# Layer-norm statistics of one stage moved from VectorE to ScalarE, with GpSimd's factors moved behind the remainders

## The edit

ScalarE sums the tile with its accumulator (`ln1_total`), GpSimd makes the negative mean, ScalarE squares the tile less its mean and sums the squares (`ln1_squares`), and GpSimd makes the factor and the offset from these. VectorE's `ln1_stats` goes. On GpSimd the negative mean takes the factors' place ahead of the remainders, and the factors follow the remainders. On ScalarE the sum stands after the first copy of the recurrence's result, the squares after the third silu, and `ln1_normal` after the square of the second normalisation's tile. Two semaphores more carry the order.

```diff
                 sp.wait_ge(ln1_t, nth(sp, ln1_t, later(n, -2)))
             sp.dma_start(xa[:, n[1] % 2, :], tile_of(xt, n)).then_inc(xa_in[n[1] % 2], 16)
 
-        def ln1_stats(dve, n):
-            dve.wait_ge(xa_in[n[1] % 2], came(dve, n, 2))
+        def ln1_total(act, n):
+
+            act.wait_ge(xa_in[n[1] % 2], came(act, n, 2))
             if past(later(n, -1)):
 
-                dve.wait_ge(ln1_p, nth(dve, ln1_p, later(n, -1)))
-            nc.vector.bn_stats(st1[:, 0:6], xa[:, n[1] % 2, :]).then_inc(ln1_v, 1)
-            aggregate(dve, st1, ln1_v, count(ln1_v, n, 1))
+                act.wait_ge(ln1_mean, nth(act, ln1_mean, later(n, -1)))
+            nc.scalar.activation(sqx[:, :], xa[:, n[1] % 2, :], ACT.Identity, accum_out=st1[:, 0:1]).then_inc(ln1_sum, 1)
+
+        def ln1_negative_mean(pool, n):
+            pool.wait_ge(ln1_sum, nth(pool, ln1_sum, n))
+            if past(later(n, -1)):
+
+                pool.wait_ge(ln1_p, nth(pool, ln1_p, later(n, -1)))
+            nc.gpsimd.tensor_scalar(st1[:, 10:11], st1[:, 0:1], -1.0 / H, None, ALU.mult).then_inc(ln1_mean, 1)
+
+        def ln1_squares(act, n):
+            act.wait_ge(ln1_mean, nth(act, ln1_mean, n))
+            if past(later(n, -1)):
+
+                act.wait_ge(ln1_p, nth(act, ln1_p, later(n, -1)))
+            nc.scalar.activation(sqx[:, :], xa[:, n[1] % 2, :], ACT.Square, bias=st1[:, 10:11],
+                                 accum_out=st1[:, 7:8]).then_inc(ln1_sq, 1)
 
         def ln1_factors(pool, n):
-            pool.wait_ge(ln1_v, nth(pool, ln1_v, n))
+            pool.wait_ge(ln1_sq, nth(pool, ln1_sq, n))
             if past(later(n, -1)):
 
                 pool.wait_ge(ln1_s, nth(pool, ln1_s, later(n, -1)))
-            norm_factors(pool, st1, ln1_p, lambda k: count(ln1_p, n, k))
+            nc.gpsimd.tensor_scalar(st1[:, 8:9], st1[:, 7:8], 1.0 / H, EPS, ALU.mult, ALU.add).then_inc(ln1_p, 1)
+            pool.wait_ge(ln1_p, reg(pool, count(ln1_p, n, 1)))
+            nc.gpsimd.tensor_tensor(st1[:, 9:10], st1[:, 8:9], mhalf[:, :], ALU.pow).then_inc(ln1_p, 1)
+            pool.wait_ge(ln1_p, reg(pool, count(ln1_p, n, 2)))
+            nc.gpsimd.tensor_tensor(st1[:, 11:12], st1[:, 9:10], st1[:, 10:11], ALU.mult).then_inc(ln1_p, 1)
 
         def ln1_normal(act, n):
             act.wait_ge(ln1_p, nth(act, ln1_p, n))
...
                             pool.wait_ge(wd_v, reg(pool, wd_done(r, m, 1)))
                             scale_parts(pool, NBH, m, SW, wd_p, lambda k: r * 6 + (3 * m + k))
                 down_scales(0, KC // 2)
+                ln1_negative_mean(pool, (0, 0))
                 ln1_factors(pool, (0, 0))
                 down_scales(KC // 2, KC)
...
                                            bank16[1 + n][:, 0:2 * (z - a) * P].rearrange("p (i a n) -> p i a n", a=2, n=P)
                                            ).then_inc(wd_c, 1)
                 down_columns(0, KC // 2)
+                ln1_total(act, (0, 0))
+                ln1_squares(act, (0, 0))
                 ln1_normal(act, (0, 0))
                 down_columns(KC // 2, KC)
...
                                          lambda k: wd_done(r, m, k), *((None, None) if m == 0 else (dn_tmp, dn_grid)),
                                          lambda: dve.wait_ge(wd_p, r * 6 + (3 * m + 3)))
                 quantise_down(0, KC // 2)
-                ln1_stats(dve, (0, 0))
                 quantise_down(KC // 2, KC)
 
             @block.tensor
...
                         nc.gpsimd.tensor_tensor(rw[:, cp, 1, oc:oc + 2, :], th[:, :, :], rw[:, cp, 0, oc:oc + 2, :],
                                                 ALU.subtract).then_inc(rwl_p, 1)
                     if runs(q):
-                        ln1_factors(pool, q)
+                        ln1_negative_mean(pool, q)
                     if runs(later(g, 5)):
                         low_inputs(later(g, 5), (0, 1, 2))
+                    if runs(q):
+                        ln1_factors(pool, q)
                     if runs(g):
                         pool.wait_ge(hq_v, nth(pool, hq_v, g, 1))
                         scale_parts(pool, NBH, 0, SQ, hq_p, lambda k: count(hq_p, g, k))
...
                             act.wait_ge(o_t, nth(act, o_t, (t, 2 * (p3[1] // 2) - 3)))
                         act.wait_ge(wkv_v, nth(act, wkv_v, p3))
                         nc.scalar.copy(rw[:, cp, 0, oc:oc + 2, :], th[:, :, :]).then_inc(rwh_s, 1)
+                    if runs(q):
+
+                        if past(g):
+                            act.wait_ge(xq_v, nth(act, xq_v, g, 6))
+                        ln1_total(act, q)
                     if runs(g):
                         silu(g, 1)
                     if runs(n5):
                         high_inputs(n5, (0, 1, 2))
                     if runs(g):
                         silu(g, 2)
+                    if runs(q):
+                        ln1_squares(act, q)
+                    if runs(g):
                         square_half(g, 0)
+                    if runs(n):
+                        if runs(q):
+                            act.wait_ge(ln1_sq, nth(act, ln1_sq, q))
+                        act.wait_ge(xq_v, nth(act, xq_v, n, 4))
+                        square(sqx[:, :], hx[:, :]).then_inc(xq_s, 1)
                     if runs(q):
                         ln1_normal(act, q)
-                    if runs(n):
-                        act.wait_ge(xq_v, nth(act, xq_v, n, 4))
-                        square(sqx[:, :], hx[:, :]).then_inc(xq_s, 1)
                     if runs(g):
                         silu(g, 3)
                         square_half(g, 1)
...
                                                        ALU.mult, ALU.mult).then_inc(fin_v, 1)
                     if runs(g):
                         gated(g, 0)
-                    if runs(q):
-                        ln1_stats(dve, q)
                     if runs(n5):
                         mix(n5)
                     if runs(g):
```

More of the change, by code:

```diff
@@ L133, in rwkv_swiglu_kernel @@
         stored = [sem(f"stored{n}") for n in range(4)]
-        ln1_v, ln1_p, ln1_s, ln1_t = (sem(n) for n in ("ln1_v", "ln1_p", "ln1_s", "ln1_t"))
+        ln1_sum, ln1_mean, ln1_sq, ln1_p, ln1_s, ln1_t = (sem(n) for n in ("ln1_sum", "ln1_mean", "ln1_sq", "ln1_p", "ln1_s", "ln1_t"))
         hT_s = sem("hT_s")
@@ L152, in rwkv_swiglu_kernel @@
         dn_t, fin_v, fin_p = sem("dn_t"), sem("fin_v"), sem("fin_p")
-        PER = {ln1_v: 2, ln1_p: 3, ln1_s: 1, ln1_t: 1, hT_s: 25, mix_v: 1, kinh_s: 3, kinl_p: 3,
+        PER = {ln1_sum: 1, ln1_mean: 1, ln1_sq: 1, ln1_p: 3, ln1_s: 1, ln1_t: 1, hT_s: 25, mix_v: 1, kinh_s: 3, kinl_p: 3,
                kvr_t: 3, exp_s: 2, cin_p: 2, cout_p: 2, wkv_v: 12, rwh_s: 1, rwl_p: 1,
```

## The computation

```python
def _layernorm(x, axis=-1, eps=1e-05):
    m = jnp.mean(x, axis=axis, keepdims=True)
    v = jnp.var(x, axis=axis, keepdims=True)
    return (x - m) / jnp.sqrt(v + eps)
...
h = _layernorm(x, axis=-1) * (1 + ca) + sa          # the first normalisation
x = x + ga * rwkv(h, ...)                           # k, v, r projections, scan over time, output projection
h = _layernorm(x, axis=-1) * (1 + cb) + sb          # the second
x = x + gb * ffn(h, ...)                            # fp4(h) @ fp4(w_gate), fp4(w_up); silu(gate) * up; fp4 @ fp4(w_down)
```

## Where the time went without the edit

| what | value |
|---|---|
| median of 3 runs | 2383.34 us (2381.4 to 2383.67) |
| the profiled execution: time, span | 2382.26 us, 2380.6 us |
| granted TensorE clock, mean of the span | 0.963 |
| TensorE busy | 2161.6 us (91%) |
| VectorE busy | 2145.7 us (90%) |
| ScalarE busy | 1338.2 us (56%) |
| GpSimd busy | 1316.7 us (55%) |
| chain that ended last | VectorE 34%, TensorE 29%, issue 19%, DMA 4% |
| one step, from bn_stats to bn_stats | 1204.08 to 1236.82 us |

### Profiler output for the unedited kernel

How to read it: one execution, slowest core, us unless ns; L and a number is a source line. 1 busy time by engine, 2 the same in 40 slices (tenths; PEclk the granted TensorE clock), 3 DMA queues, 4 the chain that set the end, 5 groups by cost and what they waited for, 6 DMA issues and landing times.

```text
span 2380.6 us, 51622 instructions
## 1 busy us (share of the span) xinstructions
PE 2161.6 (91%) x14272; PEld 1399.9 (59%) x14272; DVE 2145.7 (90%) x3304; ACT 1338.2 (56%) x2790; POOL 1316.7 (55%) x1872
## 2 busy tenths in 40 slices
PE   4414799999999999999999999999999999999986
PEld 1313566666666666666666666666666666666643
DVE  7974899999999999999999999999999999999965
ACT  3546566665566655666566655666556665666211
POOL 6724565556555556555555556555565556655431
PEclk9656899999999999999999999999999999999998
DMA  5401122322223222322122231222222232222221
GB/s 173 165 5 40 26 54 56 79 61 52 51 56 79 65 46 51 75 65 63 42 53 76 65 54 50 70 64 62 49 53 69 65 62 48 72 55 56 52 47 42
DMA packets 302456, 146.93 MB, mean 62 GB/s; under 512 B 266928, under 2 KB 266928, under 8 KB 301112
## 3 DMA queue, kind: packets, MB, share of 16 engines
q1 hardware_dynamic: 295200, 143.01, 25.3%
q10 hardware_dynamic: 6944, 0.29, 0.2%
HBM read 63.47 MB, written 16.86 MB: 34 GB/s over the span
## 4 chain that ended last, share of the span: by engine, by line
DVE 34%; PE 29%; issue 19%; DMA 4%; ACT 2%; DVEq 2%; SPq 2%; POOL 1%; POOLq 0%; ACTq 0%
PE bank L1116 20%; PE bank L1202 8%; DVE amax L345 5%; DVE tq L353 5%; DMA h2T<-h2l 3%; DVE h L1064 3%; DVE nq L355 3%; DVE h2l L360 3%; DVE h L351 2%; DVE inv L347 2%; DVE bank L349 2%; ACT sq L365 2%; SPq L786 1%; PE bank L1132 1%; DVE ek L1096 1%
## 5 line engine op out<-in xcount | busy, mean ns | idle before, releaser
L1116 PE MATMUL bank<-w_gu,xT 128*128 128x352 f16 x6144 | 929.4, 313 | 20.6 <-DMA xT<-hxl 14.7
L1116 PEld LDWEIGHTS bank<-w_gu,xT 128*128 128x128 f16 x6144 | 600.5, 98 | 348.6 <-DMA xT<-hxl 11.8
L1116 PE MATMUL bank<-mixed,w_pr 128*128 128x256 f16 x4608 | 514.9, 273 | 12.7 <-POOL mixed L813 12.4
L1202 PE MATMUL bank<-w_dn,h2T 128*128 128x512 f16 x2112 | 481.4, 383 | 46.1 <-DMA h2T<-h2l 40.7
L1116 PEld LDWEIGHTS bank<-mixed,w_pr 128*128 128x128 f16 x4608 | 451.4, 98 | 79.7 <-ACT mixed L894 12.8
L1202 PEld LDWEIGHTS bank<-w_dn,h2T 128*128 128x128 f16 x2112 | 204.1, 99 | 299.9 <-DMA h2T<-h2l 65.4
L365 ACT ACTIVATE sq<-h 128x704 bf16<-128x704 f32 (+1 forms) x143 | 111.2, 778 | 399.2 <-DVE h L351 398.8
L388 POOL TENSOR_SCALAR st<-st 128x1 f32<-128x1 f32 x128 | 116.9, 913 | 315.3 <-DVE st L384 314.8
L287 ACT ACTIVATE before<-bank,a_before 128x128 f32<-128x128 f32 x768 | 274.6, 480 | 16.2 <-ACT before L280 12.8
L287 ACT ACTIVATE mixed<-bank,a_now 128x128 f32<-128x128 f32 x768 | 277.9, 550 | 0.0
L901 ACT ACTIVATE sg<-bank 128x352 f32<-128x352 f32 x256 | 117.6, 459 | 210.8 <-PE bank L1116 209.8
(11 more groups left out here) (117 smaller groups left out, 3110.1 us busy)
## 6 DMA issues: line engine op xcount, KB each, us to landing
xa<-in_L_attn_x_dram SPq DMA_DIRECT2D x64, 256.0 KB, 2.7
x<-in_L_attn_x_dram SPq DMA_DIRECT2D x64, 256.0 KB, 2.8
out_dram<-x SPq DMA_DIRECT2D x64, 256.0 KB, 2.1
tab<-mod_dram SPq DMA_DIRECT2D x8, 1024.0 KB, 4.7
h2T<-h2l SPq DMA_TRANSPOSE x256, 2.7
x<-in_L_wmod_dram SPq DMA_DIRECT2D x3, 1024.0 KB, 5.2
mixed<-in_L_wmod_dram SPq DMA_DIRECT2D x3, 1024.0 KB, 6.0
mixed<-in_L_ffn_w_down_dram SPq DMA_DIRECT2D x4, 704.0 KB, 5.8
```

The costliest lines, as they stand in the source:

```text
L1116: last = nc.tensor.matmul(out, left[k][a], right[k][b], start=(k == 0 and i == 0), stop=(k == n - 1 and i == 2))
L1202: last = nc.tensor.matmul(ps_o[:, :], h2T[:, a, k, :], w_dn[:, b, k, :], start=(k == 0 and i == 0), stop=(k == IC - 1 and i == 2))
```

## Forecast, written ahead of the run

TensorE, nearly full in the steady steps, was taken as the bound: of its 0.46 us idle in a 32.7 us step, half, 0.23 us, times 64 steps wins 15 us, giving 2368 us, range 2350 to 2392.

## Measured

Run time went up by 0.68%.

The changed kernel takes 2398.52 us (median of 4 runs, 2396.51 to 2399.66), the kernel before on the same chip 2382.37 us: ratio 1.0068, 95% interval 1.0051 to 1.0085. It is 16 us slower; 2368 was forecast.

The account below looks back on a forecast made before the run.

Parts of the forecast that it names:

- That 0.90 us leave VectorE's queue and the second gating product therefore moves up by about 0.8 us: VectorE, steady step: without the statistics, 0.90 us leave its queue and the second gating product starts about 0.8 us earlier.
- That ScalarE's two passes fall into its idle time: ScalarE, steady steps: the two added passes fit its idle time, as it has 241.41 us of work in 400.
- That GpSimd's new operation, the negative mean, ends 2.4 us and the remainders 6.4 us behind the first gating product: GpSimd, steady step: with VectorE's addition earlier, the new operation ends near 1206 and the remainders near 1210.
- That the block scales come about 0.2 us late and 0.6 us a step is left: GpSimd to VectorE, steady step: scales wanted 0.85 us earlier come about 0.2 us late, leaving 0.6 us won on VectorE.
- in the sum: Whole run: half of TensorE's 0.46 us idle time a step, 0.23 us, won in each of 64 steps: 15 us.
- The other side: GpSimd, each step: factors take 2.5 us or more, block scales come near 1215, 0.3 us more, 2402 us; chance 0.20.

## Review

### Why the prediction was wrong

The forecast was 2368 us, 15 us faster; measured were 2398.5 us, 16 us slower. The main cause is the new order: GpSimd's factors of the normalisation moved behind the three remainders, and with them ScalarE's normalisation behind a square. With that order alone, and the statistics left on VectorE, the kernel took 2400.9 us, 18 us more than the kernel before (2382.9 us; ratio 1.0079, 95% interval 1.0062 to 1.0096). Below, a full step is the mean of six steps in the middle of the run, without a turn of the loop (its jump back, once in eight steps).

- **That 0.90 us leave VectorE's queue and the second gating product therefore moves up by about 0.8 us: the step that failed.** It moved up by 0.03 us (2.97 us behind the first gating product, 3.00 before). The mixing addition that stands behind the statistics now starts while GpSimd's subtraction for the recurrence's result is running, and it lasts 2.61 us instead of 1.76 us. With the statistics taken off VectorE and nothing added anywhere it lasted 2.62 us in the full steps and 1.75 us at the loop's turns, where the subtraction was already over; a step fell by only 0.05 us, to 32.69 us. The statistics themselves had taken 0.68 us beside that subtraction, no longer than elsewhere (0.69 us), so they cost the step next to nothing. The Trainium skill states the rule (SBUF — State Buffer, "Who interferes with whom" and "Summary: rules for kernel authors"): a VectorE instruction with two SBUF inputs contends with a GpSimd instruction that reads SBUF, and the second one to issue blocks until the first has finished. The trace agrees: the addition has two inputs in SBUF and ends 1.6 to 1.7 us behind the subtraction's end in every full step looked at, and the statistics read one.
- **That ScalarE's two passes fall into its idle time: right in the full steps, wrong in the prologue.** In a full step VectorE waits 0.26 us for the square of the second half, as before. In the prologue the passes stand ahead of a square that the weights' quantisation needs: VectorE waited 4.43 us for it instead of 0.27 us, and all that follows came 3.1 us later by it.
- **That GpSimd's new operation, the negative mean, ends 2.4 us and the remainders 6.4 us behind the first gating product: they ended 3.1 and 7.2 us behind it.** The negative mean took 1.75 us, beside the addition that had been expected to be early, and GpSimd then waited 0.70 us more for ScalarE's first 16-bit copy of that addition's result. So the remainders could not start earlier either. Before the change GpSimd had made the factors while it waited for ScalarE's 16-bit copies; with the order alone changed it stood idle for 2.7 us a step at that place, and the factors' time was added to the way to the block scales.
- **That the block scales come about 0.2 us late and 0.6 us a step is left: missed.** VectorE waits 0.60 us for them, having come no earlier. A small scaling of VectorE ahead of that wait got 0.40 us shorter, and a step is 0.22 us longer (32.97 for 32.75 us). With the scales put ahead of the factors, and ScalarE's normalisation behind its last silu, a step was 32.74 us and the kernel took 2381.6 us.
- **The start was not in the sum.** It counted 64 equal steps. While the pipeline fills, VectorE and TensorE are not full (77 and 65 us busy of the 100 us from 200 to 300 us in the kernel before), and the normalisation of the next tile is itself on the path: behind the remainders it waits for some 3.4 us of GpSimd's work that it did not need. By the seventh of VectorE's long reciprocals, of which each step has one, the changed kernel was 11.1 us behind, 3.1 us of it from the prologue; 0.5 us were there before the first changed instruction. With the first eight tiles normalised in the old way the kernel took 2385.6 us, 13 us less than the changed kernel.
- **The other side was seen, at a chance of 0.20.** It named block scales that come after VectorE's old need for them and 0.3 us more a step, 2402 us. The direction was right, and a step grew by 0.22 us. But the reason that it gave, factors of 2.5 us or more, was not the one: they took 1.9 us, and the remainders ahead of them ended 0.9 us later than forecast. Over the steps the growth is 9.6 us, and 5.9 us came back at the loop's turns, so the larger part of the 16 us is the start, which neither sum held. That 2402 us lies near the time measured is luck.

The gain from the emptier VectorE appears in one place: with the statistics left out from tile 8 on, and the order as before, the kernel took 2370.9 us, 12 us less, and in its trace 11 us were won at the loop's six turns. GpSimd's factors no longer waited for VectorE in that run either, and the two were not separated. The changed kernel keeps about half of that, 5.9 us.

### What to carry to other kernels

Before work is taken from a full engine, look at what ran beside it on the engine with which it can block: an instruction that is not blocked may be filling the wait of the next one, and then its removal wins nothing. Before an operation is moved behind others in a queue, look for the idle time that it filled where it stood, and ask who waits for the work behind its new place. Sum the prologue and the filling of the pipeline on their own: there the latency of one tile counts, which the full steps hide.

### What the runs showed of the hardware

An activation with an accumulator is two instructions on ScalarE: the pass (0.63 us for the sum, 0.71 us for the squares, 128x512 each) and a read of the accumulator of 0.19 us. So statistics that took VectorE 0.86 us of work took ScalarE 1.73 us, and two hand-overs to GpSimd.

Blocking goes both ways. In the filling of the pipeline, after the change, the addition started first, and GpSimd's subtraction, 1.15 us in a full step, took 2.22 us; VectorE's and GpSimd's timelines there:

```profile
218.91 1.76 DVE L1101 TENSOR_TENSOR mixed<-mixed,before 128x1536 f32<-128x1536 f32 x1 [2.13 <-ACT mixed L306]
```

```profile
219.46 2.22 POOL L857 TENSOR_TENSOR rw<-th,rw 128x512 f16<-128x512 f32 x1 [7.14 <-ACT rw L942]
```

The subtraction ended at 221.68, 1.01 us behind the addition's end.
